# Where the value product for the state is made: VectorE or GpSimd, in a gated linear attention with a routed feed-forward

### What is the reference?

```python
log_D = where(ltr, cs[1:] - cs.T[:-1], -inf) + ig.T     # cs: cumulated log_sigmoid(fg)
max_log_D = max(log_D, axis=-1)
C = (q @ k.T / sqrt(DH)) * exp(log_D - max_log_D)
normalizer = maximum(abs(C.sum(-1)), exp(-max_log_D))
h = C / (normalizer + 1e-6) @ v
x = x + h * rsqrt(mean(h**2) + 1e-6)
# feed-forward: expert(layernorm(x)) * gate, added to x
```

### What was edited?

`scaled_values` moves from VectorE's program to GpSimd's. There it is called for chunk 0 after the first three masks, and for chunk s+1 at the head of step s, ahead of the mask of chunk s+3. It waits for the weights (`tok_ready`) by itself.

```diff
+            def scaled_values(n):
+
+                b, c = divmod(n, CH)
+                pool.wait_ge(ve_ready, n + 1)
+                if n == 0:
+                    pool.wait_ge(tok_ready, 1)
+                if n == HN:
+                    pool.wait_ge(tok_ready, 2)
+                if n_state(n) > 2:
+                    pool.wait_ge(state_done, n_state(n) - 2)
+                w = tok[:, b // HB, c, b % HB * NH:(b % HB + 1) * NH].unsqueeze(2).broadcast_to([P, NH, H1])
+                nc.gpsimd.tensor_tensor(vp[:, n_state(n) % 2],
+                                        ve[:, n % 4, 0:NH * H1].rearrange("p (h d) -> p h d", h=NH), w,
+                                        ALU.mult).then_inc(vp_ready, 1)
...
+            scaled_values(0)
             for s in range(NT):
+                if s + 1 < NT and (s + 1) % CH < CH - 1:
+                    scaled_values(s + 1)
                 if s + 3 < NT:
                     mask_m(s + 3)
...
-            def scaled_values(n):
-
-                b, c = divmod(n, CH)
-                dve.wait_ge(ve_ready, n + 1)
-                if n_state(n) > 2:
-                    dve.wait_ge(state_done, n_state(n) - 2)
...
             dve.wait_ge(cstb_set, 3)
-            scaled_values(0)
             for s in range(NT):
...
                     dve.wait_ge(tok_ready, 2)
                     dve.wait_ge(chdec_ready, 2)
-                if s + 1 < NT and (s + 1) % CH < CH - 1:
-                    scaled_values(s + 1)
```

### Where does the old version spend its time?

The page is one execution under the profiler, slowest core; times in us unless marked ns, Lnnn a source line. Parts: engine busy times, 40 slices in busy tenths (PEclk is TensorE's granted clock), DMA queues, the critical chain, the costliest instruction groups (busy, mean ns, idle before and its releaser), DMA issues.

```text
span 280.3 us, 4934 instructions
## 1 busy us (share of the span) xinstructions
PE 229.7 (82%) x1540; PEld 195.2 (70%) x1540; DVE 173.6 (62%) x497; ACT 105.5 (38%) x285; POOL 126.6 (45%) x129
## 2 busy tenths in 40 slices
PE   1998876665996996996685575899999999999990
PEld 1897746443874665675484474899999999999980
DVE  3584837499979889999998620334534445445330
ACT  1347469645375685769433540001001010010110
POOL 6220043121375454524788271236455465564642
PEclk9999996895999799799996569689999999999996
DMA  7950198399988676142821055347788798991010
GB/s 207 347 145 13 33 322 289 104 326 233 325 270 273 219 241 198 37 116 57 298 80 39 6 199 149 78 133 241 247 295 251 288 323 273 318 391 31 21 27 17
DMA packets 37674, 52.30 MB, mean 187 GB/s; under 512 B 6387, under 2 KB 22266, under 8 KB 37648
## 3 DMA queue, kind: packets, MB, share of 16 engines
q1 hardware_dynamic: 35344, 47.86, 54.8%
q0 software_dynamic: 2304, 4.12, 4.3%
HBM read 40.92 MB, written 9.58 MB: 180 GB/s over the span
## 4 chain that ended last, share of the span: by engine, by line
PE 50%; DVE 20%; DMA 8%; POOL 7%; issue 6%; ACT 5%; SPq 3%; POOLq 1%; DVEq 0%; ACTq 0%
PE pq L839 23%; PE pq L847 10%; DMA decay<-mrows 4%; POOL small L414 4%; PE pq L691 3%; PE pown L635 3%; PE pown L722 3%; ACT decay L520 2%; POOL xbuf L406 2%; DVE rowsX L1105 2%; PE pq L676 1%; DVE st L1109 1%; DMA rowsX<-in_x_dram 1%; DVE decay L1012 1%; DVE hs L1101 1%
## 5 line engine op out<-in xcount | busy, mean ns | idle before, releaser
L839 PE MATMUL pq<-qkT,W 128*128 128x96 f32 x512 | 68.8, 290 | 0.0
L839 PEld LDWEIGHTS pq<-qkT,W 128*128 128x128 f32 x512 | 66.9, 206 | 0.1
L453 POOL DMA_INDIRECT out_dram<-qkT x32 | 29.1, 911 | 46.9 <-DVE qkT L1250 46.6
L622 ACT ACTIVATE qkT<-pq 128x160 f32<-128x160 f32 x32 | 9.7, 304 | 95.1 <-PE pq L839 95.1
L1241 DVE TENSOR_TENSOR qkT<-pq,qkT 128x160 f32<-128x160 f32 x32 | 10.4, 324 | 47.9 <-ACT qkT L622 47.9
L520 ACT ACTIVATE decay<-decay,tok 128x128 f32<-128x128 f32 x128 | 39.0, 387 | 1.4 <-POOL decay L390 1.4
L390 POOL TENSOR_SCALAR_AFFINE_SELECT decay<-decay 128x1024 f32<-128x1024 f32 x16 | 18.7, 1168 | 41.9 <-DMA decay<-mrows 41.7
L691 PE MATMUL pq<-qm,qkT 128*128 128x512 f32 x64 | 36.2, 695 | 0.0
L722 PE MATMUL pown<-ve,decay 128*128 128x96 f32 x256 | 32.5, 283 | 2.1 <-DVE hs L1033 2.1
L722 PEld LDWEIGHTS pown<-ve,decay 128*128 128x128 f32 x256 | 31.5, 201 | 2.3 <-issue 2.3
L847 PE MATMUL pq<-W,qkT 128*80 128x256 f32 x128 | 33.0, 381 | 0.0
(11 more groups left out here) (141 smaller groups left out, 361.3 us busy)
## 6 DMA issues: line engine op xcount, KB each, us to landing
decay<-mrows SPq DMA_DIRECT2D x16, 512.0 KB, 6.0
W<-in_L_ffn_w_gate_dram SPq DMA_DIRECT2D x32, 256.0 KB, 4.1
W<-in_L_ffn_w_up_dram SPq DMA_DIRECT2D x32, 256.0 KB, 4.4
W<-in_L_ffn_w_down_dram SPq DMA_DIRECT2D x32, 256.0 KB, 5.0
xbuf<-xinit SPq DMA_DIRECT2D x1, 2600.0 KB, 14.6
qkT<-xbuf SPq DMA_DIRECT2D x8, 325.0 KB, 3.7
qm<-qkT SPq DMA_DIRECT2D x64, 32.0 KB, 3.0
out_dram<-base SPq DMA_DIRECT2D x16, 128.0 KB, 2.1
```

What stands on the lines that cost most here:

```text
L453: nc.gpsimd.indirect_dma_start(out=out_rows, out_offset=bass.IndirectOffsetOnAxis(ap=erow[0:C, d % NR, D + 3:D + 4].bitcast(U32), axis=0), ...
L839: last = nc.tensor.matmul(o_, w, extT[:, e % 2, g, :], start=(g == 0), stop=(g == G - 1))
```

### How fast was the old version?

| | before |
|---|---|
| median time of 3 runs | 283.29 us (282.7 to 283.56) |
| the profiled execution's own time | 282.14 us |
| its span | 280.3 us |
| PE busy | 229.7 us (82%) |
| DVE (VectorE) busy | 173.6 us (62%) |
| ACT (ScalarE) busy | 105.5 us (38%) |
| POOL (GpSimd) busy | 126.6 us (45%) |
| mean granted TensorE clock | 0.913 |

### What was expected?

Pace: gate rows and their transfers up to 80 us; VectorE nearly gapless 54 to 150 us, most relief off the path. -1.35 - 0.4 + 0.7 + 0.7 + 0.6 = about +0.3 on 283.3: 283.6 us, 8 in 10 between 281.6 and 285.8.

### Faster or slower?

Slower: a run takes 1.3% more time than it did.

| | before | with the change |
|---|---|---|
| median, mean of 20 executions each | 282.64, 282.13 us | 284.94, 285.09 us |
| lowest to highest | 278.69 to 284.72 us | 283.24 to 288.63 us |
| the profiled execution's own time, its span | 282.14, 280.3 us | 283.43, 281.6 us |

The kernel became slower: the ratio of this kernel's time to the kernel before is 1.0128, with a 95% interval of 1.0092 to 1.0164, and the difference of the means is 3.0 us (2.1 to 3.9). Executions of one kernel spread without a gap over 3 to 9 us here, and the ratios compare only those within 1.5% of each kernel's fastest, so I give beside each ratio the difference of the means of all executions, with a 95% interval drawn from them.

The account below looks back on a forecast made before the run.

Parts of the forecast that it names:

- Most of VectorE's relief is off the path; about 1.75 us counts: Chunk loop: of 6.0 us of products from 60 us on, only 1.35 and perhaps 0.4 us are saved for good.
- those of chunks 13 and 12: VectorE's products taken as saved for good: the one at 122.91 us, 1.35 us, and perhaps 0.4 us of chunk 12's.
- The way I named to the other side: Port conflicts fall into gaps, all products between 100 and 130 us count, about 3.2 us: 280.7 us; chance of faster 0.28.
- Products right behind the power collide with the scaling and the add: GpSimd's product excludes VectorE's SBUF operations: about 0.7 us each at chunks 10 and 14; at 6 and 8 replaces mask's cost.
- The late start costs 0.6 us: First product comes behind three masks; TensorE waits some 3 us, an existing gap absorbs most, 0.6 us reaches the end.

### Why was the prediction wrong?

The main cause: the first of the twelve products for the state, made by GpSimd behind three masks, comes at 41.85 us instead of 38.11 us. TensorE, which takes that state sum ahead of the scores of chunk 1, idles 3.5 us for it, and those scores end at 46.41 instead of 41.55 us. With this one product alone on GpSimd and the other eleven on VectorE the kernel took 2.9 us more by the mean of all executions (1.5 to 4.3), as much as the whole change cost (3.0 us, 2.1 to 3.9). With all twelve on GpSimd but the first one made ahead of the masks, it took 0.5 us less than before (-1.5 to 0.5), and 3.4 us less (1.9 to 4.9) than with the one product moved. The port conflicts do not explain that: VectorE's scaling and add took 15.6 us in all with the first product early, and 14.5 us after the change.

The measured 284.94 us lies within the stated 281.6 to 285.8 us, but that is the width of the range and no merit of the sum: a change of +0.3 us was forecast, and 3.0 us came.

- *Most of VectorE's relief is off the path; about 1.75 us counts.* Right. With no products on either engine (the weighting left out) the kernel took 2.0 us less (0.9 to 2.9), although VectorE had spent 8.7 us on them. Which of the products count (the forecast named those of chunks 13 and 12) was not tested. In the trace after the change VectorE waits 3.7 us for GpSimd's power, against 2.2 us before: time saved there turned into waiting. The way I named to the other side, 3.2 us of relief that counts, did not come.
- *Products right behind the power collide with the scaling and the add, 1.4 us in all.* Right in size, not quite in form. The scaling took 1.10 us instead of 0.69 us at four places, 1.6 us more in all; the add took 1.46 us twice, as often as before. Per place, scaling and add together changed by -0.4, +0.4, +1.2 and +0.4 us at chunks 6, 8, 10 and 14, where 0, 0, +0.7 and +0.7 were forecast. All twelve on GpSimd with an early first one is 1.4 us slower than no products (0.4 to 2.6); this counts everything that the products cost there, and that it equals the forecast 1.4 is in part luck. The Trainium skill says under "SBUF — State Buffer", section "SBUF: two separate sides", that whichever starts first of a VectorE operation with two SBUF inputs and a GpSimd operation that reads SBUF gets the shared ports for the whole instruction, and the other blocks. The trace agrees: 81.63 + 0.62 = 82.25 us is the end of GpSimd's product, and the scaling begun at 81.69 us then needed 0.54 us more, near its own 0.69 us. Putting the products ahead of the power gave their place to the masks at two of the four, with scalings of 1.56 us, and no time was won (+3.2 us against before, 2.1 to 4.3).
- *The late start costs 0.6 us, since an existing gap absorbs most of the 3 us.* Here the prediction failed. The wait was foreseen, and so was its length; its term in the sum was mis-sized, 0.6 us against 2.9 us (1.5 to 4.3). With 2.9 us in its place the sum is -1.75 + 1.4 + 2.9 = +2.6 us, which the measured 3.0 us agrees with. The gap that was to absorb it is there: before the change TensorE idled 2.79 us ahead of the second state sum (41.55 to 44.34 us), with the change not at all. On TensorE and VectorE the delay is even gone soon after: the scores of chunk 2 start at 48.45 us (before 48.71), and VectorE's decayed scores of chunk 2 at 54.21 us (before 56.30). The forecast stopped there, and the time was lost all the same.

How the delay reaches the end is known in part. I compare two pairs of traces that differ in the first product's place: the kernel before and the one with one product moved; and, with all twelve on GpSimd, the first one early and the first one late. (The traced executions lie 4.5 and 4.7 us apart, more than the means.) GpSimd's masks of chunk 6, in this order:

```profile
71.88 1.10 POOL L390 TENSOR_SCALAR_AFFINE_SELECT decay<-decay 128x1024 f32<-128x1024 f32 x1 [7.42 <-DMA decay<-mrows]
74.22 1.10 POOL L391 TENSOR_SCALAR_AFFINE_SELECT decay<-decay 128x1024 f32<-128x1024 f32 x1 [9.75 <-DMA decay<-mrows]
70.77 1.10 POOL L390 TENSOR_SCALAR_AFFINE_SELECT decay<-decay 128x1024 f32<-128x1024 f32 x1 [7.57 <-DMA decay<-mrows]
73.19 1.11 POOL L390 TENSOR_SCALAR_AFFINE_SELECT decay<-decay 128x1024 f32<-128x1024 f32 x1 [9.47 <-DMA decay<-mrows]
```

GpSimd's first power of the head norm, just ahead of this mask, still starts nearly together (61.19 and 61.20 us; 59.28 and 59.79 us). Then the mask waits for its gate rows: their transfer is issued at 64.80 and 64.91 us, and at 63.17 and 63.67 us, but the mask starts 2.3 and 2.4 us later in the kernel with the late product. The DMA engines are full in this stretch, so this is where the loss shows first.

Why this transfer comes later is not found. In the two kernels with the late product the DMA engines had idled from 45 to 50 us (share 0.17 after the change, 0.12 with one product moved, against 0.68 before), but holding back the second expert's weights in the kernel before made the same hole (0.23) and cost nothing (-0.5 us, -1.4 to 0.5), and the kernel with the first product early has a hole too, from 50 to 55 us (0.25). Sending these weights ahead in the changed kernel left +2.2 us (1.3 to 3.2), although the mask of chunk 6 then started at 69.76 us. With the 2.6 MB fill of the experts' buffer sent early, +1.6 us were left (0.2 to 2.9), and +1.2 us (-0.2 to 2.5) against the kernel before with the same early fill, which leaves the fill's share undecided. Nor is it TensorE's clock in this stretch: the scores behind the wait took 2.83 us instead of 1.88, but with the wait filled by idle matmuls, at full clock from 40 to 65 us and with the first state sum 2.2 us later still, the kernel lost 4.5 us (3.4 to 5.7). The rest of the way stays open, also whether the late state sum or the late scores behind it carry the loss: no kernel was run that takes the scores ahead of the state sum.

### What carries over to other kernels?

When work moves to another engine, look first at its first instance: what stands ahead of it in the new engine's order, and what the consumer does behind it in its own. Here one product of twelve, 0.63 us long and 3.7 us late, cost more than all the others brought, and calling it ahead of the masks it does not depend on takes the loss away (though no gain is left either: -0.5 us, -1.5 to 0.5). A gap that swallows a delay on the compute engines does not show that the delay is gone: here TensorE had caught up by 48.45 us, and the kernel still lost 2.9 us. And a relief of a busy engine is to be priced by leaving the work out: 8.7 us of work were worth 2.0 us.

### What did the runs show of the hardware that was not expected?

GpSimd multiplies 128x264 float32 in 0.63 us here, in 0.62 to 0.69 us over the twelve, where VectorE needs 0.42 us undisturbed and up to 1.35 us beside a mask. In the kernel before, GpSimd's own float32 add of 80x256 takes 0.736 us. So the cost per element of one GpSimd operation did not carry over to the other: 0.76 us had been worked out from the add. A product just ahead of VectorE's scaling lengthened it from 0.69 to 1.10 us, a mask to 1.56 us.
